# ScalarE's turn behind a product: two slots instead of four for most results, four instead of two for one norm

### What does this kernel compute?

```python
def _branch(x_in, z, conv_w, conv_b, xp_w, dt_w, dt_b, A_log, Dp):
    xc = silu(causal_conv(x_in, conv_w) + conv_b)        # 4 taps
    dt, Bm, Cm = split(xc @ xp_w.T, [64, 80])
    dt = softplus(dt @ dt_w.T + dt_b)
    # scan over the sequence, for each of the 16 states n:
    #   h = exp(dt * -exp(A_log)) * h + dt * x * B ;  y = sum_n h * C + D * x
    return y * silu(z)

def attn(u):
    x_in, z = split(u @ in_proj_w.T, 2)
    y = branch_fwd(x_in, z) + flip(branch_bwd(flip(x_in), flip(z)))
    return y @ out_proj_w.T

def ffn(x):
    return (silu(x @ wg.T) * (x @ wu.T)) @ wd.T          # wg, wu, wd: int32 * (1/127)

x = x + layernorm(attn(layernorm(x)))
x = x + layernorm(ffn(layernorm(x)))
```

### Which lines change?

ScalarE's general lag goes from 4 to 2 slots: this moves its part of `dt_fwd`, `dt_bwd`, `gate_proj`, `x1_t`, `in_proj`, `x_proj`, `c_t`, `d_term`, and the reciprocal deviation (rstd) for `out_proj` and `down_proj`, two slots earlier in its list. `norm_x1` goes from 2 to 4; `norm_in` stays at 4, now by name. `conv_fwd`, `conv_bwd`, `x_t` and `z` stay at 2. The lists of the other engines do not change.

```diff
 LAGS = {
     "sp": {"": (4, {"gate": 0, "z": 0, "down_proj": 6})},
-    "act": {"": (4, {"conv_bwd": 2, "norm_x1": 2, "x_t": 2, "conv_fwd": 2, "z": 2})},
+    "act": {"": (2, {"norm_x1": 4, "norm_in": 4, "x_t": 2, "conv_fwd": 2, "z": 2})},
     "dve": {"stats": (0, {}), "": (2, {"gate": 0, "up_proj": 0, "gated_t": 0})},
     "pool": {"": (8, {})},
 }
```

### Where does the old version spend its time?

How to read it: one execution, slowest core, us unless ns; L and a number is a source line. 1 busy time by engine, 2 the same in 40 slices (tenths; PEclk the granted TensorE clock), 3 DMA queues, 4 the chain that set the end, 5 groups by cost and what they waited for, 6 DMA issues and landing times. The chain is left out here.

```text
span 2050.4 us, 23519 instructions
## 1 busy us (share of the span) xinstructions
PE 1577.8 (77%) x6976; PEld 1008.3 (49%) x6976; DVE 1836.2 (90%) x1879; ACT 1372.4 (67%) x1976; POOL 1590.6 (78%) x844
## 2 busy tenths in 40 slices
PE   7778677787867878778777887778877787868567
PEld 3454454454645445454553545445454454645454
DVE  4999899998989989899898998999898998988982
ACT  3777747758667685767857677685866768666531
POOL 1988887788868887688876888778887888878950
PEclk9989778999988999899988999899998999989558
DMA  3111111010201111111110111101111011101100
GB/s 118 57 33 41 31 57 37 32 52 28 67 27 41 42 47 47 29 39 47 47 42 29 49 37 57 37 26 50 29 57 38 31 52 32 52 31 37 47 21 11
DMA packets 55568, 86.42 MB, mean 42 GB/s; under 512 B 7954, under 2 KB 21522, under 8 KB 55444
## 3 DMA queue, kind: packets, MB, share of 16 engines
q1 hardware_dynamic: 55444, 84.92, 13.7%
HBM read 80.18 MB, written 4.72 MB: 41 GB/s over the span
## 5 line engine op out<-in xcount | busy, mean ns | idle before, releaser
L487 POOL TENSOR_TENSOR drive<-dtx,b_wide 128x1024 f32<-128x1024 f32 x512 | 1205.8, 2360 | 242.7 <-DVE h L802 241.6
L802 DVE TENSOR_TENSOR_SCAN h<-decay,drive 128x1024 f32<-128x1024 f32 x512 | 1166.6, 2279 | 59.1 <-issue 54.4
L654 PE MATMUL h_t<-ident,h 128*128 128x128 f32 x4096 | 636.4, 301 | 314.3 <-DVE acc L826 289.7
L547 ACT ACTIVATE decay<-dt,a_neg 128x511 f32<-128x511 f32 x1024 | 661.3, 681 | 290.2 <-DVE h L802 287.3
L654 PEld LDWEIGHTS h_t<-ident,h 128*128 128x128 f32 x4096 | 516.0, 155 | 606.5 <-DVE h L802 449.9
L826 DVE SCALAR_TENSOR_TENSOR acc<-h_t,c_nat,acc 128x512 f32<-128x512 f32 x765 | 538.1, 730 | 46.6 <-PE h_t L654 41.3
L506 POOL TENSOR_TENSOR acc<-acc,h_scaled 128x512 f32<-128x512 f32 x255 | 324.3, 1272 | 11.4 <-ACT h_scaled L561 11.3
L561 ACT ACTIVATE h_scaled<-h_t,c_nat 128x512 f32<-128x512 f32 x256 | 174.6, 682 | 226.4 <-PE h_t L654 208.7
L694 PE MATMUL banks<-wide,conv_diag 128*128 128x512 f32 x512 | 248.9, 606 | 25.5 <-ACT dt L624 18.8
L533 ACT ACT_TABLE_LOAD x183 | 234.8, 1283 | 3.2
L518 POOL TENSOR_TENSOR dtx<-dt,xc 128x512 f32<-128x512 f32 x64 | 80.8, 1268 | 142.5 <-ACT dt L624 142.5
(11 more groups left out here) (75 smaller groups left out, 922.7 us busy)
## 6 DMA issues: line engine op xcount, KB each, us to landing
b_wide<-b_rows SPq DMA_DIRECT2D x256, 256.0 KB, 3.2
x<-in_u SPq DMA_DIRECT2D x16, 512.0 KB, 5.1
out<-x SPq DMA_DIRECT2D x16, 256.0 KB, 2.2
w_in<-in_in_proj_w SPq DMA_DIRECT2D x1, 1024.0 KB, 6.2
acc<-in_w_gate SPq DMA_DIRECT2D x1, 768.0 KB, 5.5
acc<-in_w_up SPq DMA_DIRECT2D x1, 768.0 KB, 7.0
h<-in_w_down SPq DMA_DIRECT2D x1, 768.0 KB, 8.8
w_out<-in_out_proj_w SPq DMA_DIRECT2D x1, 512.0 KB
```

Of the source, the lines that this page charges most:

```text
L487: pool.tensor_tensor(drive[:, at:at + 2, :], dtx[:, r, j:j + 2, :], b_wide[:, step % B_RING, :].unsqueeze(1).broadcast_to([P, 2, L]), ALU. ...
L547: act.activation(decay[:, slot % RING, lo:lo + L - 1], dt[:, r, j, lo:lo + L - 1], ACT.Exp, scale=a_neg[:, r, j, n:n + 1]).then_inc(decay_ ...
L654: last = pe.transpose(h_t[:, number % 2, j * P:(j + 1) * P], h[:, step % 2, j, t * P:(t + 1) * P], ident[:, :])
L802: dve.tensor_tensor_scan(pair(h[:, step % 2], j), pair(decay, bank), pair(drive, slot % DRIVES), 0.0, ALU.mult, ALU.add).then_inc(scan_mad ...
```

### How fast was the old version?

| what | before |
|---|---|
| time, median of 3 runs | 2051.81 us (2050.97 to 2052.47) |
| the profiled execution: its own time | 2052.22 us |
| the profiled execution: its span | 2050.4 us |
| VectorE busy | 1836.2 us (90%) |
| GpSimd busy | 1590.6 us (78%) |
| TensorE busy | 1577.8 us (77%) |
| ScalarE busy | 1372.4 us (67%) |
| granted TensorE clock, mean | 0.883 of full speed |

### Did it help?

New time over old: 0.9689, so faster.

| what | before | after |
|---|---|---|
| time, median | 2051.39 us (2050.44 to 2052.47) | 1987.34 us (1986.24 to 1989.45) |
| ratio | | 0.9689, 95% interval 0.9672 to 0.9706 |
| the profiled execution: its own time, span | 2052.22, 2050.4 us | 1989.45, 1987.7 us |
| VectorE busy | 1836.2 us (90%) | 1834.5 us (92%) |
| ScalarE busy | 1372.4 us (67%) | 1377.3 us (69%) |

What follows compares the result with a forecast made beforehand. The prediction took VectorE, busy for 90% of the span, to bound the loop. Its terms summed as 2052 - 48 + 21 = 2025 us, with a range of 1998 to 2056 us.

Steps and rivals of the forecast that it cites:

- The gain of 48 us at the two stalls: VectorE's waits for `h_t` at `gate_proj` and at the first `up_proj`: 2.53 + 4.29 us saved in each of seven sequences.
- The loss of 21 us: ScalarE reaching pieces before their products, plus one added table load, delays `decay` pairs: about 3 us a sequence.
- The stretch of dt_fwd and conv_bwd as the place of the loss: Slower case: ScalarE binds this stretch, waits of 1.61 us there reach the scans, half the gain returns: about 2073 us.
- the 41.3 us for `h_t`: VectorE's listed total wait for `h_t`, one of three in reach, said to come from TensorE standing still.
- That ScalarE can arrive too often in a row: Slower case: four more pieces, there and at `gate_proj` and `dt_bwd`, each wait 1.61 us in seven sequences.
- The 54.4 us without a shown releaser: VectorE's wait before scans, read as `decay` tiles coming late after ScalarE's table loads.
- Nothing for the norms: Longer statistics waits, 4.57 us at x1's norm, move to `out_proj` and `down_proj`; the next `decay` is ready, so zero.

### Why the gain was right in kind and the time too high

The main cause of the outcome: ScalarE's evictions of x1's transposes and of the gate products stood four slots behind their product, although the next product that needed the same bank, or the evicted tile itself, was due only two slots behind it. TensorE works its list in order, so it stood still before that product (1.36 us before the gate products and 2.69 us before the up products of one sequence, both gone after the change), the `h_t` transposes came late, and VectorE, which sets the pace, waited for both. Moving these two evictions alone took the kernel from 2051.5 to 2000.7 us, 50.8 of the 64 us that the whole change saves.

**The gain of 48 us at the two stalls: right.** The prediction took the 2.53 and 4.29 us that VectorE lost in one sequence before the change, times seven sequences. The slots around them became 47 us shorter over those sequences. What it did not say is how much of those stalls was clock: behind its waits TensorE ran at 0.62 and 0.54 of full speed, and six gate and four up matmuls took 4.31 and 3.63 us where they took 2.74 and 1.88 us after the change. For these ten that is at most 1.57 + 1.75 = 3.3 of the 7.0 us that the place became shorter.

The Trainium skill says, on the page "TensorE: Matmul & The Clock Gate", Part 1 ("What's actually happening"), that "the default state is throttled, and activity releases the throttle". The trace agrees at the up products: the granted clock was 1.00 up to the end of the 2.69 us wait and 0.54 behind it, and 1.00 where the wait had gone. At the gate products it does not tie the clock to the 1.36 us wait: the clock stood at 0.50 in that wait already, and behind an equal wait, in the kernel with dt_fwd alone moved, it was 1.00.

**The loss of 21 us: wrong, and this is the step that failed.** The prediction priced early arrival at about 3 us a sequence: ScalarE would reach its pieces before the products were there, wait as a convolution did (1.61 us), load one more table, and each such wait would delay the next `decay` pair and so a scan. The waits and the loads came. ScalarE's waits for products, all lines together, rose from 76 us (56 times) to 163 us (133 times); two of its lines, first before, then after:

```profile
ACT normed_t L591 <- PE banks L704: 18.4, 17, 2.7
...
ACT acc L616 <- PE banks L694: 1.0, 1, 1.0
```

```profile
ACT acc L616 <- PE banks L694: 32.0, 26, 2.7
ACT normed_t L591 <- PE banks L704: 31.8, 25, 2.7
```

The loads on one line went from 183 to 190, 7 x 1.283 = 9.0 us of ScalarE time. What failed is the overlap: nearly all of this fell into time in which ScalarE had been idle anyway, and its waits for VectorE's scans fell from 287.3 to 185.3 us. VectorE's wait before scans rose only from 54.4 to 64.7 us. With dt_bwd alone put back to four slots ScalarE still waited 151 us for products, and VectorE's wait before scans was 53.3 us, no more than before the change:

```profile
DVE h L802 <- issue: 53.3, 50, 2.1
```

The prediction had read the price at a convolution, in a stretch where ScalarE has no time to spare, and charged it in places where it has.

**The stretch of dt_fwd and conv_bwd as the place of the loss: wrong in sign.** dt_fwd alone at two slots saved 24.0 us. Some 14 us of that lie in its own slots, and they are the same stall once more: TensorE waited 2.69 us a sequence for ScalarE to empty a bank of dt_fwd, `h_t` came late, and VectorE lost 1.99 us in each of six sequences and 3.65 us in the first. The prediction had these waits in the 41.3 us for `h_t` that it listed, but counted only 2.53 x 7 = 17.7 us of them, at the gate. That ScalarE binds this stretch was read rightly: scans waited 52.3 us for `decay` there before, and 51.7 us with dt_fwd moved. The other 11.5 us were an accident of the clock: behind unchanged waits of 1.36 and 2.69 us the gate matmuls met the full clock in place of the lower one.

**That ScalarE can arrive too often in a row: right, at another place.** With dt_bwd back at four slots the changed kernel took 1979.8 us, about 7.5 us less than the full change. There a gate and a dt eviction in adjoining pairs, with their table loads, keep ScalarE busy without a pause, and the scans start within 0.1 us of the late `decay` tiles. It is not a wait for a product, and it is a third of the loss that was forecast. The 54.4 us without a shown releaser, which the prediction read as late `decay` tiles, are just that: each of the 36 scans starts 0.08 to 0.09 us behind the end of its `decay` pair.

**Nothing for the norms: right.** With the norms' part undone the kernel took 1984.2 us, the same within the intervals, although ScalarE's waits for statistics differ by 62 us between the two.

In sum, from the starts of the scans: about 47 us at x1 and the gate, some 12 us in the dt_fwd stretch and 9 us in slots 58 to 76, less 6 us at dt_bwd. The prediction had 48 less 21, and nothing for the two other places that gained. Moving x1_t, the gate and dt_fwd alone gave 1984.3 us, so no other part of the change is needed. In slots 58 to 76, 1.4 us shorter a sequence, VectorE's waits before `acc` are gone (0.57 us for `h_t` and 0.69 us with no shown releaser in the sixth sequence). The gate alone gives half of it (34.91 to 34.20 us) and the three evictions nearly all (33.60 us, in that sequence); the norms are ruled out, and nothing more was isolated.

### What carries over to other kernels?

Where two engines hand buffers back and forth in order, put the eviction at the slot where the next user of the buffer stands, not behind it, unless the evicting engine has no time to spare there, as at dt_bwd. Look for every place where the same stall occurs, not for the largest alone. When an engine is to arrive earlier and wait longer, subtract the time in which it is idle today before you charge the wait to the engine that sets the pace. A wait of the in-order engine ahead of the bottleneck can be worth more than its length where the clock falls behind it (here 2.69 us, and then 3.63 us of products in place of 1.88), and gains at one stall need not add with gains elsewhere that move the same clock.

### What was not expected of the hardware?

The same wait (1.36 us before the gate products) was followed by six matmuls of about 4.3 us in most sequences of the kernel before and of 2.81 us in its second, with the granted clock at 0.62 and at 1.00. With dt_fwd alone moved they took 2.81 us in all of these sequences. A difference of 1.9 us a sequence, 11.5 us of the whole time, thus came from slots in which nothing had been changed.

A change of ScalarE's table cost the 1.283 us of the load and no more in these timelines: a gate eviction ended at 1087.51 + 1.09 = 1088.60, the load started at 1088.62 and took 1.28, and the next `decay` started at 1089.91. The Trainium skill, "ScalarE: Activation LUTs", "What ACT_TABLE_LOAD costs", states the same 1283 ns for the load and a drain of about 1380 ns on top; no gap of that size stands beside these loads, and the measurement decides.
